# Other places for GpSimd's and VectorE's low parts, a bank for each batch in the last sums, seven more constant matmuls

**Profile.** The page is one execution under the profiler, slowest core; times in us unless marked ns, Lnnn a source line. Parts: engine busy times, 40 slices in busy tenths (PEclk is TensorE's granted clock), DMA queues, the critical chain, the costliest instruction groups (busy, mean ns, idle before and its releaser), DMA issues. The chain is left out here.

```text
span 287.2 us, 6350 instructions; the slowest of 8 cores (278.2 to 287.2 us)
## 1 busy us (share of the span) xinstructions
PE 260.0 (91%) x2642; PEld 211.5 (74%) x2642; DVE 187.3 (65%) x376; ACT 114.3 (40%) x262; POOL 152.8 (53%) x170
## 2 busy tenths in 40 slices
PE   3999799699969989999999869899999789999993
PEld 2888357589958657899999548696665557888882
DVE  4855899865997494688994457445738943744343
ACT  2635153224423422444433532623232837554550
POOL 3380514898999880499979920545049990000000
PEclk9999999989999997999999999999989959999998
DMA  6995396965600596398896999200400000000001
GB/s 159 311 289 126 112 312 203 377 172 199 234 8 2 167 284 283 108 318 272 288 323 177 304 298 313 102 0 3 146 3 0 2 2 0 2 0 2 0 2 37
DMA packets 15121, 42.63 MB, mean 148 GB/s; under 512 B 1838, under 2 KB 8934, under 8 KB 11510
## 3 DMA queue, kind: packets, MB, share of 16 engines
q0 software_dynamic: 3456, 25.17, 25.8%
q1 hardware_dynamic: 11340, 16.93, 19.6%
q10 hardware_dynamic: 298, 0.14, 0.2%
HBM read 41.97 MB, written 0.26 MB: 147 GB/s over the span
## 5 line engine op out<-in xcount | busy, mean ns | idle before, releaser
L217 POOL TENSOR_TENSOR g_ws_lows<-g_ws_raw 128x512 bf16<-128x512 f32 x80 | 87.1, 1122 | 25.5 <-DVE g_sh_zt L644 14.3
L217 DVE TENSOR_TENSOR g_ws_lows<-g_ws_raw 128x2048 bf16<-128x2048 f32 x18 | 51.3, 2850 | 0.0
L195 POOL DMA_INDIRECT g_ws_raw<-in_L_ffn_W,g_ws_idx x24 | 31.6, 1317 | 36.8 <-PE banks L1094 11.5
L1094 PE MATMUL banks<-e_ztr,g_ws_raw 128*128 128x256 bf16 (+6 forms) x512 | 48.1, 248 | 0.0
L1094 PEld LDWEIGHTS banks<-e_ztr,g_ws_raw 128*128 128x128 bf16 x512 | 43.5, 155 | 1.4 <-issue 0.2
L1160 ACT ACTIVATE g_e_acted<-banks,g_eb_col 128x256 f32<-128x256 f32 (+6 forms) x64 | 19.7, 379 | 39.8 <-PE banks L1094 39.8
L1185 DVE SCALAR_TENSOR_TENSOR banks<-banks,g_eb_col,g_e_acted 128x256 f32<-128x256 f32 (+6 forms) x64 | 19.6, 366 | 23.1 <-PE banks L1094 23.1
L1116 PE MATMUL banks<-g_ws_raw,g_e_hg 128*128 128x256 bf16 (+5 forms) x176 | 26.8, 279 | 4.1 <-DVE g_e_hg L1191 3.9
L1094 PE MATMUL banks<-e_ztr,g_ws_lows 128*128 128x256 bf16 (+6 forms) x256 | 26.9, 243 | 0.0
L1284 DVE TENSOR_TENSOR g_e_hg<-banks,g_e_hg 128x512 bf16<-128x512 f32 x16 | 11.1, 691 | 21.6 <-ACT g_e_hg L1279 21.5
L1116 PEld LDWEIGHTS banks<-g_ws_raw,g_e_hg 128*128 128x128 bf16 (+5 forms) x176 | 17.1, 104 | 10.4 <-DVE g_e_hg L1191 4.6
(11 more groups left out here) (329 smaller groups left out, 460.8 us busy)
## 6 DMA issues: line engine op xcount, KB each, us to landing
g_ws_raw<-in_L_ffn_w SPq DMA_DIRECT2D x16, 512.0 KB, 10.0
g_ws_raw<-in_L_xattn_Wkv SPq DMA_DIRECT2D x4, 1024.0 KB, 13.5
g_ws_raw<-in_L_xattn_Wq SPq DMA_DIRECT2D x1, 1024.0 KB, 7.1
g_ws_raw<-in_L_xattn_Wout SPq DMA_DIRECT2D x1, 1024.0 KB, 9.4
dp_ctx<-in_ctx SPq DMA_DIRECT2D x1, 512.0 KB, 5.3
g_ws_raw<-in_L_ffn_W,g_ws_idx POOLq DMA_INDIRECT x24, 8.6
g_sh_x<-in_x SPq DMA_DIRECT2D x1, 256.0 KB, 2.9
dp_win<-in_L_xattn_W_in SPq DMA_DIRECT2D x1, 256.0 KB, 5.9
```

What stands on the lines that cost most here:

```text
L195: pool.indirect_dma_start(out=self.raw[:, i % self.SLOTS, :], out_offset=None, in_=self.tables[which], in_offset=bass.IndirectOffsetOnAxis ...
L217: eng.tensor_tensor(self.lows[:, i % self.SLOTS, cols], self.raw[:, i % self.SLOTS, cols], self.tops(i)[:, cols], ALU.subtract).then_inc(s ...
L1094: mm = pe.matmul(self.S.ps[:, bank, i * cap:(i + 1) * cap], self.stream.part(chunk, wp, KD)[:, k, m:HID0:self.TILES], self.ztr[:, r % 2, a ...
```

**Timings so far.**

| | us |
|---|---|
| time before, median of 3 runs | 287.81 (285.4 to 289.33) |
| the profiled execution's own time | 289.1 |
| its span, slowest core (core 4) | 287.2 |
| spans of the 8 cores | 278.2 to 287.2 |
| busy: TensorE | 260.0 (91%) |
| busy: VectorE | 187.3 (65%) |
| busy: GpSimd | 152.8 (53%) |
| busy: ScalarE | 114.3 (40%) |

**Computes.**

```python
# layer 0, mixture: top-2 of 8 experts, hidden 1024
h = jnp.einsum('td,edh->eth', xf, W0) + b0[:, None, :]
g = jax.nn.silu(jnp.einsum('td,edh->eth', xf, W1) + b1[:, None, :])
y = jnp.einsum('eth,ehd->etd', h * g, W2) + b2[:, None, :]
out = jnp.einsum('te,etd->td', combine.reshape(n * s, NUM_EXPERTS), y)

# layer 1, behind its cross attention: latent attention, then 8 experts with hidden 512
scores = jnp.einsum('bhsk,bhtk->bhst', Q[..., :KPH], K) / math.sqrt(KPH)
attn = jax.nn.softmax(scores, axis=-1)
ao = jnp.einsum('bhst,bhtv->bhsv', attn, V)
...
mla_out = ao @ o_w + o_b
h1 = jnp.einsum('bsd,edf->ebsf', mla_out, w1) + b1[:, None, None, :]
h1 = jax.nn.gelu(h1, approximate=False)
h2 = jnp.einsum('ebsf,efd->ebsd', h1, w2) + b2[:, None, None, :]
moe_out = jnp.einsum('bse,ebsd->bsd', combine, h2)
return hs + 0.3 * moe_out

# the whole
x = x + jnp.tanh(g_xattn[0]) * _L0_xattn_ref(_layernorm(x, axis=-1), ctx_2048, ...)
x = x + jnp.tanh(g_ffn[0]) * _L0_ffn_ref(_layernorm(x, axis=-1), ...)
x = x + jnp.tanh(g_xattn[1]) * _L1_xattn_ref(_layernorm(x, axis=-1), ctx_2048, ...)
x = x + jnp.tanh(g_ffn[1]) * _L1_ffn_ref(_layernorm(x, axis=-1), ...)
```

**Change tried.** The parts of the first mixture that are moved: GpSimd makes the low part of chunk 2 before it fetches chunks 4 to 7 and no longer after them; its splits 5 to 8 and the low part of chunk 11 change places with fetches; its fetch of a gate chunk waits for the last gate products and no longer for the last up products; VectorE makes the low parts of chunks 7, 9 and 10 in steps 6, 8 and 10, and no longer in 5, 6 and 7. GpSimd waits for the second norm's low part (`nx.split`) before it takes up the low parts of the output weights and of the second mixture's first expert. In the last expert of the second mixture each batch entry has a PSUM bank of its own and is summed to its end before the other one's last pair, so that VectorE can collect it alone. Seven constant matmuls are added in the latent attention, 3, 2 and 2.

```diff
--- before.py
+++ after.py
@@ -1128,7 +1128,7 @@
         elif r >= 0 and which == 2:
             pool.wait_ge(self.stream.s_used, KC + 3 * (r + 1))
         elif r >= 0:
-            pool.wait_ge(self.s_up, self.last[r] + 1)
+            pool.wait_ge(self.s_up if which == 1 else self.s_gate, self.last[r] + 1)
         self.stream.gather(pool, Stream.FFN0 + n)
 
     def combine(self, pe, r):
@@ -1221,7 +1221,8 @@
         self.pairs = hid // P // 2
         self.n = E * self.pairs
         self.hid_rows = hid // P
-        self.s_gate, self.s_prod, self.s_hi, self.s_lo, self.s_y = (c.sem(n) for n in ("gate", "prod", "hi", "lo", "y"))
+        self.s_gate, self.s_prod, self.s_hi, self.s_lo, self.s_y, self.s_first = (
+            c.sem(n) for n in ("gate", "prod", "hi", "lo", "y", "first"))
 
     def in_weights(self, e, wp):
         return self.stream.part(self.first + e, wp, KD, 0, Stream.WIDTH // 2)
@@ -1231,6 +1232,11 @@
 
     def product_bank(self, n):
         return self.S.ps[:, n % 4, :]
+
+    def sums(self, e, b):
+
+        bank = self.YB[e % 2] if (e, b) != (E - 1, 1) else 0
+        return self.S.ps[:, bank, b * D:(b + 1) * D]
 
 
     def up(self, pe, n):
@@ -1253,15 +1259,18 @@
         if mp == 0 and e >= 2:
             pe.wait_ge(self.s_y, NT * (e - 1))
         pe.wait_ge(self.s_lo, n + 1)
-        for i in range(2):
+        split = e == E - 1
+        order = [(i, b) for b in range(NT) for i in range(2)] if split else [(i, b) for i in range(2) for b in range(NT)]
+        for i, b in order:
             m = 2 * mp + i
-            for b in range(NT):
-                for j, (wp, ap) in enumerate(PASSES):
-                    mm = pe.matmul(self.S.ps[:, self.YB[e % 2], b * D:(b + 1) * D],
-                                   self.hg[:, n % self.SLOTS, ap, i * T + b * P:i * T + (b + 1) * P],
-                                   self.down_weights(e, wp)[:, m, :],
-                                   start=(m == 0 and b == 0 and j == 0), stop=(m == self.hid_rows - 1 and j == 2),
-                                   skip_group_check=True)
+            for j, (wp, ap) in enumerate(PASSES):
+                mm = pe.matmul(self.sums(e, b),
+                               self.hg[:, n % self.SLOTS, ap, i * T + b * P:i * T + (b + 1) * P],
+                               self.down_weights(e, wp)[:, m, :],
+                               start=(m == 0 and j == 0 and (split or b == 0)), stop=(m == self.hid_rows - 1 and j == 2),
+                               skip_group_check=True)
+            if split and (i, b, mp) == (1, 0, self.pairs - 1):
+                mm.then_inc(self.s_first, 1)
         if mp == self.pairs - 1:
             mm.then_inc(self.stream.s_used, 1)
 
@@ -1286,12 +1295,17 @@
 
     def collect(self, dve, e):
         S = self.S
-        dve.wait_ge(self.stream.s_used, self.first + e + 1)
+        if e < E - 1:
+            dve.wait_ge(self.stream.s_used, self.first + e + 1)
+        else:
+            dve.wait_ge(self.s_first, 1)
         dve.wait_ge(self.gate.s_cw, self.gate.k + 1)
         if e > 0:
             dve.wait_ge(self.s_y, NT * e)
         for b in range(NT):
-            dve.scalar_tensor_tensor(out=S.x[:, b, :], in0=S.ps[:, self.YB[e % 2], b * D:(b + 1) * D],
+            if (e, b) == (E - 1, 1):
+                dve.wait_ge(self.stream.s_used, self.first + e + 1)
+            dve.scalar_tensor_tensor(out=S.x[:, b, :], in0=self.sums(e, b),
                                      scalar=self.gate.cw[:, b, e:e + 1], in1=S.x[:, b, :],
                                      op0=ALU.mult, op1=ALU.add).then_inc(self.s_y, 1)
 
@@ -2039,9 +2053,9 @@
             low = lambda n: W.low(pool, Stream.FFN0 + n)
             for n in range(4):
                 ffn0.fetch(pool, n)
+            low(2)
             for n in range(4, 8):
                 ffn0.fetch(pool, n)
-            low(2)
             low(5)
             la.split_piece(pool, 0)
             ffn0.fetch(pool, 8)
@@ -2052,14 +2066,16 @@
             low(8)
             cross.consts(pool)
             la.consts(pool)
-            for n in range(3, 7):
+            for n in range(3, 5):
                 la.split_piece(pool, n)
             for n in range(11, 14):
                 ffn0.fetch(pool, n)
-            for n in range(7, 9):
+            low(11)
+            for n in range(14, 16):
+                ffn0.fetch(pool, n)
+            for n in range(5, 9):
                 la.split_piece(pool, n)
-            low(11)
-            for n in range(14, 19):
+            for n in range(16, 19):
                 ffn0.fetch(pool, n)
             low(14)
             for n in range(19, 22):
@@ -2070,6 +2086,7 @@
             low(20)
             low(23)
             W.low(pool, Stream.Q)
+            nx.split(pool)
             W.low(pool, Stream.OUT)
             W.low(pool, Stream.FFN1)
             for b in range(NT):
@@ -2271,13 +2288,16 @@
             la.turn_maxima(pe, 1)
             for half in range(2):
                 la.turned_scores(pe, 1, half)
-            for half in range(2):
-                la.values(pe, 0, half)
+            la.values(pe, 0, 0)
+            S.keep_clock(pe, 1, 3)
+            la.values(pe, 0, 1)
             la.out_biases(pe)
             la.values(pe, 1, 0)
             la.turn_outputs(pe, 0)
+            S.keep_clock(pe, 5, 2)
             la.values(pe, 1, 1)
             la.output(pe, 0)
+            S.keep_clock(pe, 6, 2)
             la.turn_outputs(pe, 1)
             la.output(pe, 1)
 
@@ -2333,7 +2353,7 @@
             for r in range(1, E):
                 ffn0.mark(dve, r)
 
-            steps = {1: 3, 2: 4, 4: 6, 5: 7, 6: 9, 7: 10, 11: 12, 12: 13, 14: 15, 15: 16, 16: 18, 17: 19, 18: 21, 19: 22}
+            steps = {1: 3, 2: 4, 4: 6, 6: 7, 8: 9, 10: 10, 11: 12, 12: 13, 14: 15, 15: 16, 16: 18, 17: 19, 18: 21, 19: 22}
             for n in range(N0 + LAG):
                 if 1 <= n <= N0:
                     ffn0.low(dve, n - 1)
```

**Estimate beforehand.** The prediction took TensorE to bound the first mixture, stopping only for late VectorE or GpSimd. Its terms, 2 + 2.7 - 1.5 + 1.7 + 0.8 + 0.4, made 6.1 us, taken as 5.5: 282.3 us, range 277.5 to 286.5.

**After the run.** New time over old: 1.007, so slower.

The changed kernel takes 290.55 us (median of 20 runs, 287.7 to 296.86), the kernel before 288.11 us: a ratio of 1.007, with a 95% interval of 1.0045 to 1.0095. It is slower by 0.7%, where 282.3 us, about 2% faster, was forecast. Some executions of every kernel show the cores of a die at a lower clock and take longer: medians here are of all runs, ratios of the others alone, so the two need not agree.

What follows compares the result with a forecast made beforehand.

Steps and rivals of the forecast that it cites:

- the two waits of the first experts: First mixture: TensorE's 2.50 us wait for GpSimd's first low part, counted 2 us gain; its 2.70 us wait, counted 2.7.
- the low part behind the constants: First mixture: a 1.24 us TensorE wait grows, as a 2.28 us VectorE subtraction now follows the constants; minus 1.5 us.
- the norm's gate: Second norm: its two scalings, 1125 and 1350 ns against 408, give back their stretch; 1.7 us gain, price hidden.
- the constant matmuls: Latent attention: new matmuls cost 0.5 us, a kept clock gives back 2; at 60% counted as 0.8 us gain.
- TensorE bounds the first mixture: From 60 to 161 us TensorE stops only where VectorE or GpSimd is late.
- The early low part of GpSimd: First mixture: part made before four fetches ends a 2.50 us wait and half clock, slows VectorE; 2 of 4.2 us counted.
- The wait of 2.7 us in step 6: First mixture: TensorE's 2.70 us wait behind a VectorE subtraction of 5.34 us goes; 2.7 us gain.
- the strongest way to a slower time: First product 3 us late, the one behind constants 4 more, clock drops 2 each, matmuls keep nothing: 294 us.
- The split last sums: End of the kernel: splitting the last sums saves one scaling; 0.4 us gain.
- The base of the sum: One core's rows; other cores were up to 9 us shorter, so 5.5 us was taken instead of 6.1.

Runs made afterwards that it cites:

- the first experiments: Table put back, low part in step 9, no constant matmuls (each on the changed kernel), early low part alone (kernel before): 289.52, 286.71, 290.24, 288.08 us, against 288.68.
- the eight kernels: The kernel before (288.11 us), the changed one (290.55 us) and six experiment kernels, which measured from 286.71 to 292.73 us.

**Why the prediction was wrong.**

The main cause of the slower time is where the new table puts VectorE's low part of chunk 10: in step 10, behind the constants of the later stages (2.5 to 5.5 us of small operations) and ahead of the product that TensorE needs next. In six of eight cores TensorE stood 2.2 to 3.6 us for it and then ran 3.4 or 6.8 us at half clock. Moving that one subtraction a step earlier, with all else of the change kept, brought the kernel from 1.007 to 0.9935 of the time before (286.71 us), and the stretch from the third to the fifth expert from 33.2 to 29.8 us, where the kernel before had 30.0. That explains the slower time, not the whole distance to the forecast of 282.3 us: 4.4 us are still missing then, and they lie in the terms below.

Point by point, against the steps of the forecast of 282.3 us:

- Added up, the forecast's terms made a gain of 6.1 us. The stages, as means of the eight cores and without one core's 17 us at half clock in the cross attention, make a loss of about 0.3. Of the difference 1.1 us lie in the two waits of the first experts (4.7 counted, 3.6 gained), 1.7 in the low part behind the constants, 1.7 in the stretch behind the fifth expert, 0.3 in the norm's gate and 1.7 in the constant matmuls.
- TensorE bounds the first mixture and stops only where VectorE or GpSimd is late: right. All that was gained or lost there lies in such waits and in the half clock behind them.
- The early low part of GpSimd, 4.2 us at stake, 2 us counted because it slows a VectorE without slack: right. Done alone on the kernel before, it shortened the stretch from the first up matmul to the third expert's by 2.1 us; VectorE's small router operations, 0.77 us before, took 4.05 us beside it.
- The wait of 2.7 us in step 6 goes: it went, but as a mean of the cores the table was worth 1.7 us there: with the old table put back into the changed kernel, the wait of 1.9 us or more stood in four of eight cores and not in all.
- The low part behind the constants, counted as minus 1.5 us: this term was mis-sized. The stretch from the third to the fifth expert lost 3.2 us by the mean of the cores, about 1.9 us of it in waiting (0.8 us before, 2.65 now) and the rest in half clock (a mean of 0.9 us before, 4.1 now, of which about half is lost time). The forecast named this mechanism as part of the strongest way to a slower time, with 4 us for this wait and 2 more for the clock; the sum had 1.5 for both.
- Stage C, from the fifth expert to the end of the mixture, was not in the sum at all: the forecast took it as bound by TensorE, since no wait stood there before. It lost 1.7 us by the mean, and 4 us or more in three cores. On two of these GpSimd's low part of chunk 14 came late, 4.9 and 7.2 us behind the fifth expert's first matmul where it had come 1.1 to 1.2 us behind it. That comes of the new order of splits: with the low part of chunk 10 moved a step earlier, four of eight cores had this wait, and with GpSimd's old order besides none had. On the third a VectorE subtraction took 6.54 us beside GpSimd's pieces, and TensorE waited 3.15 us. Here GpSimd's earlier fetch of the gate chunks is the likely maker and not a shown one: the wait stood in 11 of 40 cores of the kernels that have it and in none of 24 without, but in the one pair that differs in it alone in one core of eight against none. Putting either part back did not shorten the stretch (44.4 us with both new, 44.4 with the old fetch wait, 44.2 with the old order); the two together were not put back. Having no wait was not having slack: in the kernel before the same two subtractions met in all eight cores, 0.83 to 0.89 us apart in their starts, and VectorE's kept its 2.27 us; 0.36 us apart it took 6.54.
- The gate for the second norm, 1.7 us: right in its mechanism, 1.4 us by the mean. On core 4 the two scalings fell from 1125 and 1350 ns to 411 and 413, and the low parts that were put off made no engine wait 0.4 us or more in any core.
- The constant matmuls, counted as a gain of 0.8 us with a kept clock at 60%: wrong. The clock fell behind the first three of them (7.9 us of half clock in the latent attention, 7.2 before), the other four ran at half clock, and they cost 0.8 us; without them the stretch to the router took 32.5 us, with them 33.3.
- The split last sums, 0.4 us: right, 4.5 to 4.1 us behind the last matmul.
- The base of the sum was one core in one execution. The slowest core of the profiled execution before had four stretches of half clock ahead of the last sums, 17 us in all, where the fastest had one of 6.8. That it went from 287.2 to 279.1 us says little: over 20 runs of the changed kernel this core took 277.4 to 285.5 us, and the time is the slowest of eight. By the medians of the timed runs (of the kernel before, those timed beside the first experiments) the mean span of the cores went from 283.1 to 284.3 us and the slowest from 286.8 to 288.7, so most of the loss is in the mean and some 0.6 us in a wider spread.

The Trainium skill, page "SBUF — State Buffer", section "Who interferes with whom", says that a VectorE instruction with two SBUF inputs contends with a GpSimd instruction that reads SBUF, and that the shared ports are an exclusive lock. The traces agree on the size: beside four GpSimd pieces of 4.03 us in all, 2.28 us became 6.54, longer by 4.26. The same section says that the order of issue decides who blocks; by the recorded starts it was VectorE's that began first, by 0.36 us, and that was stretched, so here the measurement differs, or the recorded start is not the moment at which the ports are taken.

**What to carry to other kernels.**

In a queue that runs in program order, a filler belongs ahead of a step with room behind it, not in the step that already holds other fillers: add up all that stands between two products that the bounding engine needs. Where two engines stretch each other's operations, a stage without a wait may still have no slack, so look at how far apart their long operations start, on every core, before moving anything that feeds them. And size a gain on the mean of the cores, then ask what it does to the slowest.

**What the runs showed of the hardware.**

The collision of the two subtractions has two outcomes with nearly the same starts. With VectorE's begun 0.36 us before GpSimd's four pieces, VectorE's took 6.54 us and the pieces 4.03; on another core, with 0.88 us between them, VectorE's took 2.27 us and the pieces 7.34. The distance of the recorded starts does not decide it alone: on core 7 of the same kernel, near 101 us, VectorE's began 0.38 us first and kept 2.29 us. Timeline of GpSimd, changed kernel, core 0 (VectorE's began at 138.00, its next subtraction at 142.62):

```profile
138.88 7.34 POOL L217 TENSOR_TENSOR g_ws_lows<-g_ws_raw 128x512 bf16<-128x512 f32 x4
```

In the first outcome VectorE's 6.54 us span all four pieces, not one: it did not get its turn between GpSimd's instructions. In the second it did: of core 0's pieces, read one by one, the first took 2.30 us beside VectorE's first subtraction, the next two 1.04 each, and the fourth 3.09 beside VectorE's next, which took 2.71. GpSimd's indirect fetches are stretched in the same way, 0.94 us alone and 2.71 and 2.83 on cores 3 and 0 beside a VectorE subtraction. In the first mixtures of the eight kernels none of 756 fetches without a VectorE low part beside it took over 1.5 us, and 267 of 524 with one took over 2.
